# Three low parts of the mixing stage on GpSimd instead of VectorE, each behind the cast that follows a root

## The chip, the cores and the metric

The kernel runs on the eight cores of one Trainium2 chip. Each core takes 128 of the 1024 rows and all weights, and no core talks to another. Each core has five engines with their own instruction streams, tied by semaphores: TensorE (PE) for products, VectorE (DVE) and ScalarE (ACT) for elementwise work, GpSimd (POOL), and SyncE (SP), which here issues the loads. The time is device time of the slowest core in microseconds. Before the change the median of three runs is 457.01 us (456.75 to 457.49).

## The reference

`x` is 1024 x 2048; four tables give each row 4 x 4 strengths. What matters here is the middle, the mixing of four complex states per row, and the measurement behind it:

```python
R = jnp.einsum('bnd,ned->bne', attn_r, int_Wr) - jnp.einsum('bnd,ned->bne', attn_i, int_Wi)
I = jnp.einsum('bnd,ned->bne', attn_r, int_Wi) + jnp.einsum('bnd,ned->bne', attn_i, int_Wr)
...
phase = jnp.arctan2(Ii * Rj - Ri * Ij, Ri * Rj + Ii * Ij)
f = jnp.cos(phase) * strength[..., None]
sup_r = jnp.einsum('bijd,bjd->bd', f, R)
sup_i = jnp.einsum('bijd,bjd->bd', f, I)
...
mr = sup_r @ meas_Mr.T - sup_i @ meas_Mi.T
mi = sup_r @ meas_Mi.T + sup_i @ meas_Mr.T
amp = jnp.sqrt(mr ** 2 + mi ** 2)
```

Ahead of it stand two encoders (2048 x 2048 twice each) and attention over the four states, behind it a layer with a norm and three dense layers. All is fp32. The cosine of the phase between states i and j is the dot product of the two complex numbers over the product of their lengths, so the kernel needs lengths, their inverses and products, and no arctangent.

## The kernel before

Weights come in 177 chunks of 128x1024 fp32 (512 KB), in the order of `STREAM`, by DMA from SP's queue into a ring (`raw_ring`). TensorE multiplies in three passes, so each chunk is split: a high part, a cast by ScalarE (`highs`, L465), and a low part, the full chunk less its high part (`lows`, helper `low_part`, L131), mostly by VectorE. Chunks in `PLAIN` aren't split. `pool_splits(c)` names the chunks whose low part GpSimd makes: before the change the first four of the mixing weights (`EARLY_SPLIT`) and all from the third measurement chunk on. A consumer waits by `wait_low` for a count on the semaphore of the engine that makes it. A chunk's buffer for the parts comes free when TensorE has used the chunk five before it, and its raw buffer is loaded anew once the low part is made.

The mixing stage (`INT`, 16 chunks, here chunks 0 to 15) has four chunks for each state n: two of the real weights, two of the imaginary. TensorE computes states 0, 1, 2 in whole (`mix`), state 3 in two halves of the columns (`side`), the first half over all four of its chunks 12 to 15, then the second. Next to it, for each state m from 0 to 2, ScalarE copies the result out (`mixed_out`), squares it, later takes the root (`length`, L601) and flags zeros (L602), and then casts the next chunks. VectorE adds the squares (`length2`, L888), makes low parts, multiplies earlier states' unit vectors by this state (`early_dot`: a product `couple` over both parts, L908, and the addition of its two halves, L910), inverts the length (`inverse_length`, L892), makes the unit vector (L898) and cosines (L917), and makes low parts again. State 0 has no early dot, state 1 has one (with state 0), state 2 has two. State 3 is done in halves: `last_products` (L926), `last_dots` (L933), half an inverse (L892) and `last_cosines` (L941).

When `mix` is through, TensorE sums strengths times cosines: `add_zeros` (L1318), `add_weights` (L1326) for the early couples, then for the last ones of each half, with a part of another layer's product between (`top_x_product`, L1230). VectorE weighs the states with these sums (`weighted`, L949), TensorE turns and adds them (`superpose`, L1337), and the four measurement chunks follow.

Each engine runs its own list in a written order; nothing is reordered. On VectorE the low parts stand where `lows(until)` is called between the steps above, on ScalarE the casts by `highs(until)`, on GpSimd all low parts in one row behind its part in attention.

Of the kernel before, what the change touches and what calls it, by code (L numbers as in the profile page):

```python
# [54 lines left out]
FIRST = {name: sum(n for _, n in STREAM[:i]) for i, (name, _) in enumerate(STREAM)}  # L55
# [18 lines left out]
EARLY_SPLIT = range(FIRST["INT"], FIRST["INT"] + 4)  # L74
# [24 lines left out]
    return c < ENCODERS and c % 8 == 0  # L99


def pool_splits(c):

    if c < ENCODERS:
        return False
    if c < FIRST["MEAS"] + 2:
        return c in EARLY_SPLIT
    return True


def lows_through(c):

    return sum(i not in PLAIN and pool_splits(i) == pool_splits(c) for i in range(c + 1))
# [15 lines left out]
def low_part(engine, lo, full, hi):  # L129

    return engine.tensor_tensor(lo, full, hi.bitcast(F32), ALU.subtract)  # L131


def tower(nc, xT, w_all, ident_d, mask_d, vec_d, b1_d, att_b_d, rows_d, ids, tbl_0, tbl_1, tbl_2, tbl_3, y_d):
    tables = [tbl_0, tbl_1, tbl_2, tbl_3]

    with ExitStack() as ctx:
# [56 lines left out]
        def w_raw(c):  # L194
            return slot_of(raw_ring, raw_more, RAW, RAW_SLOT[c])

        def w_hi(c):
            if c in EARLY_SPLIT:
                return hi_early[:, c - EARLY_SPLIT[0]]
            return slot_of(hi_ring, hi_more, SPLIT, SPLIT_SLOT[c])  # L200

        def w_lo(c):
            if c in EARLY_SPLIT:
                return lo_early[:, c - EARLY_SPLIT[0]]
            return slot_of(lo_ring, lo_more, SPLIT, SPLIT_SLOT[c])
# [89 lines left out]
        for j in range(PAIRS):  # L295
            for part in "RI":
                if j == 0:
                    OUTPUTS += [((f"V_{part}", g), FIRST[f"V_{part}"] + 2 if g == G - 1 else None) for g in range(G)]
                c = FIRST[f"QK{j}_{part}"]
# [6 lines left out]
        OUTPUTS += [(("INT_SIDE", 0), None), (("INT_SIDE", 1), FIRST["TOPX_B"]), (("TOP", 1), FIRST["TOP1"])]  # L306
        OUTPUTS += [(("MEAS_R", 0), None), (("MEAS_I", 0), FIRST["MEAS"] + 4)]
        NTH = {name: i for i, (name, _) in enumerate(OUTPUTS)}

        OWN_BANK = {("WO_R", DT - 1): 6, ("WO_I", 0): 7}  # L310
# [14 lines left out]
        def wait_output(engine, *name):  # L325

            nth = NTH[name]
            released = OUTPUTS[nth][1]
            if released is None:
                engine.wait_ge(tile_done, sum(r is None for _, r in OUTPUTS[:nth + 1]))  # L330
            else:
                engine.wait_ge(w_used, released)
# [24 lines left out]
        def wait_low(engine, c):  # L357

            engine.wait_ge(w_lo_pool if pool_splits(c) else w_lo_dve, lows_through(c))

        def wait_high(engine, c):

            engine.wait_ge(w_hi_dve if vector_rounds(c) else w_hi_act, highs_through(c))
# [18 lines left out]
        @block.sync  # L382
        def _(sp):
            def load(c):
                before = RAW_BEFORE[c]
                if before in PLAIN:
                    sp.wait_ge(w_used, before + 1)
                elif before is not None:
                    wait_low(sp, before)
                sp.dma_start(w_raw(c), w_all[c]).then_inc(w_in[RAW_SLOT[c]], 16)  # L390

            for q in range(4):
                sp.dma_start(pre[:, q * D:(q + 1) * D], xT[:, q * D:(q + 1) * D]).then_inc(x_in[q], 16)
                load(q)
            for c in range(4, FIRST["QK1_R"]):
                load(c)

            sp.wait_ge(w_used, FIRST["L2_R"])
            sp.dma_start(x_again[:].rearrange("p k b -> p (k b)"), xT).then_inc(x_again_in, 16)
            for c in range(FIRST["QK1_R"], FIRST["MEAS"] + 4):  # L400
                load(c)

            sp.wait_ge(w_used, FIRST["TOPX_B"])
            sp.dma_start(rows[:], rows_d.partition_broadcast(P)).then_inc(rows_in, 16)
            for c in range(FIRST["MEAS"] + 4, CHUNKS):
                load(c)
            sp.wait_ge(y_made, 1)
            sp.dma_start(y_d.rearrange("b o -> o b"), y[:]).then_inc(y_stored, 16)
            sp.wait_ge(y_stored, 16)


        @block.gpsimd
        def _(pool):
            done = [0]

            def lows(until):
                for c in range(done[0], until):
                    if pool_splits(c) and c not in PLAIN:
                        wait_high(pool, c)
                        low_part(nc.gpsimd, w_lo(c), w_raw(c), w_hi(c)).then_inc(w_lo_pool, 1)  # L420
                done[0] = until

            nc.gpsimd.memset(ones[:], 1.0).then_inc(consts_set, 1)
            nc.gpsimd.memset(ones_column[:], 1.0).then_inc(consts_set, 1)
            nc.gpsimd.memset(eps_ln[:], LN_EPS).then_inc(consts_set, 1)
            nc.gpsimd.memset(eps_mag[:], MAG_EPS / HD).then_inc(consts_set, 1)
            nc.gpsimd.memset(tiny[:], TINY_LENGTH ** 2).then_inc(consts_set, 1)
            nc.gpsimd.memset(one[:], 1.0).then_inc(consts_set, 1)
            lows(8)
            pool.wait_ge(ids_in, 16)  # L430
            for f in range(N):
                pool.indirect_dma_start(
                    out=strength[:, f * N:(f + 1) * N], out_offset=None, in_=tables[f],
                    in_offset=bass.IndirectOffsetOnAxis(ap=idx[:, f:f + 1].bitcast(U32), axis=0),
                ).then_inc(gathered, 16)
            lows(ENCODERS)
            pool.wait_ge(mask_in, 16)

            def spread(j):

                pool.wait_ge(wts_made, j + 1)
                if j:
                    pool.wait_ge(turned, PAIR_TURNS + 4 * (j - 1) + 2)
                nc.gpsimd.tensor_tensor(wbd[:].rearrange("p q (m b) -> p (q m) b", m=N),  # L444
                                        mask[:].unsqueeze(1).broadcast_to([P, QG * N, GB]),
                                        wts[:].rearrange("p q m -> p (q m)").unsqueeze(2)
                                        .broadcast_to([P, QG * N, GB]), ALU.mult).then_inc(wbd_made, 1)

            for j in range(PAIRS):
                spread(j)  # L450
            lows(FIRST["MEAS"])
            pool.wait_ge(weights_added, len(EARLY) + 3)
            lows(CHUNKS)

# [620 lines left out]
        def _(pe):  # L1075
# [330 lines left out]
            for p, (a, _) in enumerate(COUPLES):  # L1406
                pe.wait_ge(zero_made, a + 1)
                for side in range(2):
                    add_zeros(p, side)
# [155 lines left out]
```

## Time and profile before

| what | us |
|---|---|
| median of three runs | 457.01 |
| the profiled execution: its time | 454.7 |
| its span, slowest core (core 1) | 452.6 |
| spans of the eight cores | 446.0 to 452.6 |
| TensorE busy | 427.3 |
| VectorE busy | 321.4 |
| ScalarE busy | 286.9 |
| GpSimd busy | 29.1 |

The span runs from the first to the last instruction of one core; the profiled execution's time is 2.1 us above it. Busy time of TensorE is modelled from pipelined matmuls, so its end is read from where the next one starts. The mixing stage lies between 346 and 393 us of the span, the sums of the cosines reach to 412.

### The profile page before, as it was taken

How to read it: one execution, taken by the hardware profiler on the slowest of the kernel's cores; microseconds unless marked ns; L12 is line 12 of the kernel's file. 1: busy time of each engine (PE TensorE's matmuls, PEld its weight loads, DVE VectorE, ACT ScalarE, POOL GpSimd, SP SyncE). 2: the span in 40 equal slices, each digit the busy share in tenths (PEclk: the TensorE clock that was granted, in tenths of full speed). 3: DMA queues.
4: the chain of work that ended last, by engine and by line, in shares of the span. 5: the costliest groups of instructions: out<-in, count | busy, mean ns of one | idle time of the engine just before them, and what ended most of it. 6: DMA issues, size and time to landing. Idle time of an engine off the chain costs nothing.

```text
span 452.6 us, 5238 instructions; the slowest of 8 cores (446.0 to 452.6 us)
## 1 busy us (share of the span) xinstructions
PE 427.3 (94%) x1932; PEld 335.4 (74%) x1932; DVE 321.4 (71%) x382; ACT 286.9 (63%) x410; POOL 29.1 (6%) x24
## 2 busy tenths in 40 slices
PE   1899997899999999999999999998999999999997
PEld 0567775577787788887688878886788887988846
DVE  2788875986959999989833376778676389996121
ACT  2665658869689987666754647757878575241232
POOL 2200000000000000000000001101181000004000
PEclk9999999589999999999999999999999999999999
DMA  7999999997999999999992231002446234425120
GB/s 213 342 333 346 344 304 331 354 316 242 289 333 302 327 342 337 328 321 336 298 320 93 68 118 48 0 1 94 151 176 184 94 125 153 135 77 175 58 93 0
DMA packets 27228, 96.20 MB, mean 213 GB/s; under 512 B 3650, under 2 KB 3779, under 8 KB 27075
## 3 DMA queue, kind: packets, MB, share of 16 engines
q1 hardware_dynamic: 26354, 95.69, 64.3%
q8 instruction: 15, 0.25, 0.2%
q10 hardware_dynamic: 722, 0.17, 0.2%
q0 software_dynamic: 128, 0.01, 0.1%
q14 instruction: 9, 0.07, 0.1%
HBM read 95.86 MB, written 0.00 MB: 212 GB/s over the span
## 4 chain that ended last, share of the span: by engine, by line
PE 53%; DMA 19%; DVE 13%; ACT 7%; issue 5%; SPq 2%; POOL 0%; ACTq 0%
PE bank L124 13%; PE bank L126 12%; PE bank L125 12%; DMA raw_more<-w_all 12%; DMA raw_ring<-w_all 7%; DVE lo_ring L131 7%; ACT hi_ring L465 3%; PE bank L1230 2%; PE bank L1326 2%; PE bank L1197 2%; PE bank L1337 2%; PE bank L1140 1%; PE bank L1216 1%; PE bank L1318 1%; SPq L390 1%
## 5 line engine op out<-in xcount | busy, mean ns | idle before, releaser
L131 DVE TENSOR_TENSOR lo_ring<-raw_ring,hi_ring 128x1024 fp32r<-128x1024 f32 x86 | 105.1, 1239 | 26.0 <-ACT hi_ring L465 25.3
L465 ACT CAST hi_ring<-raw_ring 128x1024 fp32r<-128x1024 f32 x80 | 82.9, 1051 | 30.8 <-DMA raw_ring<-w_all 20.9
L131 DVE TENSOR_TENSOR lo_ring<-raw_more,hi_ring 128x1024 fp32r<-128x1024 f32 x36 | 43.2, 1222 | 4.0 <-ACT hi_ring L465 3.4
L124 PE MATMUL bank<-hi_ring,x_hi 128*128 128x512 f32 x92 | 39.0, 424 | 6.3 <-DVE lo_ring L131 6.2
L465 ACT CAST hi_ring<-raw_more 128x1024 fp32r<-128x1024 f32 x32 | 33.2, 1050 | 14.2 <-DMA raw_more<-w_all 11.8
L124 PE MATMUL bank<-hi_ring,h_hi 128*128 128x512 f32 x92 | 36.9, 402 | 0.3 <-DVE lo_ring L131 0.2
L126 PE MATMUL bank<-hi_ring,x_lo 128*128 128x512 f32 x92 | 37.3, 405 | 0.0
L125 PE MATMUL bank<-lo_ring,x_hi 128*128 128x512 f32 x92 | 37.2, 404 | 0.0
L126 PE MATMUL bank<-hi_ring,h_lo 128*128 128x512 f32 x92 | 36.3, 395 | 0.0
L125 PE MATMUL bank<-lo_ring,h_hi 128*128 128x512 f32 x92 | 36.3, 394 | 0.0
L124 PEld LDWEIGHTS bank<-hi_ring,x_hi 128*128 128x128 f32 x92 | 18.1, 196 | 18.1 <-DVE lo_ring L131 8.6
L131 DVE TENSOR_TENSOR lo_more<-raw_ring,hi_more 128x1024 fp32r<-128x1024 f32 x22 | 26.5, 1222 | 3.4 <-ACT hi_more L465 3.2
L444 POOL TENSOR_TENSOR wbd<-mask,wts 128x1024 f32<-128x1024 f32 x4 | 7.7, 1913 | 305.6 <-DVE wts L864 305.6
L124 PE MATMUL bank<-s_hi,hi_ring 128*128 128x512 f32 x64 | 26.1, 407 | 0.0
L126 PE MATMUL bank<-s_hi,lo_ring 128*128 128x512 f32 x64 | 25.3, 395 | 0.0
L125 PE MATMUL bank<-s_lo,hi_ring 128*128 128x512 f32 x64 | 25.2, 394 | 0.0
L465 ACT CAST hi_more<-raw_ring 128x1024 fp32r<-128x1024 f32 x20 | 20.7, 1051 | 6.2 <-DMA raw_ring<-w_all 6.2
L124 PE MATMUL bank<-hi_ring,a_hi 128*128 128x512 f32 (+1 forms) x64 | 21.8, 341 | 0.9 <-DVE lo_ring L131 0.8
L126 PE MATMUL bank<-hi_ring,a_lo 128*128 128x512 f32 (+1 forms) x64 | 21.6, 338 | 0.0
L125 PE MATMUL bank<-lo_ring,a_hi 128*128 128x512 f32 (+1 forms) x64 | 21.6, 338 | 0.0
L126 PEld LDWEIGHTS bank<-hi_ring,x_lo 128*128 128x128 f32 x92 | 17.9, 194 | 4.4
L124 PEld LDWEIGHTS bank<-hi_ring,h_hi 128*128 128x128 f32 x92 | 17.3, 188 | 4.9 <-DVE lo_ring L131 1.2
(195 smaller groups left out, 934.0 us busy)
## 6 DMA issues: line engine op xcount, KB each, us to landing
raw_ring<-w_all SPq DMA_DIRECT2D x127, 512.0 KB, 8.9
raw_more<-w_all SPq DMA_DIRECT2D x50, 512.0 KB, 11.9
pre<-xT SPq DMA_DIRECT2D x4, 256.0 KB, 6.5
x_again<-xT SPq DMA_DIRECT2D x1, 1024.0 KB, 10.7
rows<-rows_given SPq DMA_DIRECT2D x1, 768.0 KB, 4.5
ident<-ident_given ACTq DMA_DIRECT2D x1, 64.0 KB, 8.4
strength<-tbl,idx POOLq DMA_INDIRECT x4
vec<-vec_given ACTq DMA_DIRECT2D x1, 48.0 KB
```

The lines of the kernel that those rows point to most:

```text
L124: nc.tensor.matmul(out, s_hi, m_hi, start=start, stop=False, skip_group_check=shared_bank)
L125: nc.tensor.matmul(out, s_hi, m_lo, start=False, stop=False, skip_group_check=shared_bank)
L126: return nc.tensor.matmul(out, s_lo, m_hi, start=False, stop=stop, skip_group_check=shared_bank)
L131: return engine.tensor_tensor(lo, full, hi.bitcast(F32), ALU.subtract)
L390: sp.dma_start(w_raw(c), w_all[c]).then_inc(w_in[RAW_SLOT[c]], 16)
L444: nc.gpsimd.tensor_tensor(wbd[:].rearrange("p q (m b) -> p (q m) b", m=N), mask[:].unsqueeze(1).broadcast_to([P, QG * N, GB]), wts[:].rear ...
L465: nc.scalar.copy(w_hi(c), w_raw(c)).then_inc(w_hi_act, 1)
L1140: tr = nc.tensor.transpose(turn_bank(i)[:, t * P:(t + 1) * P], of[:, t * P:(t + 1) * P], ident[:])
L1197: mm = nc.tensor.matmul(bank[6 + g % 2][:, h * 2 * P:(h + 1) * 2 * P], qs[:, j % 2, h, g * P:(g + 1) * P], ks[:, j % 2, h, :, g], start=Tr ...
L1230: mm = nc.tensor.matmul(mm_bank("TOP", half)[:], x_again[:, k], w_raw(TOPX[q])[:, kc * D:(kc + 1) * D], start=k == parts[0] * KC, stop=k = ...
L1326: mm = nc.tensor.matmul(weight_bank(j, side), diag[:, d], factor[:, p, SIDES[side]], start=False, stop=p == in_bank[-1], skip_group_check= ...
L1337: mm = nc.tensor.matmul(sup_bank[side][:, t * P:(t + 1) * P], mixed[:, j, part, at_column:at_column + P], ident[:], start=j == 0 and t == ...
```

## The change

Three more chunks are made by GpSimd: number 10 and 14 of the mixing weights, and the first measurement chunk. They are the chunks that ScalarE casts right behind the root and the zero flags of state 0, 1 and 2. GpSimd's list up to its wait for the sums reaches one chunk further, so that the first measurement chunk stands ahead of that wait. Casts, loads and TensorE's list are as before.

```diff
+BESIDE_RECIPROCALS = [FIRST["INT"] + 10, FIRST["INT"] + 14, FIRST["MEAS"]]
+
+
 def pool_splits(c):
...
     if c < FIRST["MEAS"] + 2:
-        return c in EARLY_SPLIT
+        return c in EARLY_SPLIT or c in BESIDE_RECIPROCALS
     return True
...
             for j in range(PAIRS):
                 spread(j)
-            lows(FIRST["MEAS"])
+            lows(FIRST["MEAS"] + 1)
             pool.wait_ge(weights_added, len(EARLY) + 3)
             lows(CHUNKS)
```

The changed kernel's lines are numbered 3 higher from `pool_splits` on (L131 is L134). In the lists that follow, `lo_ring` is the low part of a chunk, `inv` the inverse length, `couple` and `factor` the dot product and its sum.

VectorE, from the unit vector of state 0 to the sum of squares of state 2. Before:

```order
L131 TENSOR_TENSOR lo_ring<-raw_ring,hi_ring 128x1024 x3
L888 TENSOR_TENSOR unit<-unit 128x512
L131 TENSOR_TENSOR lo_ring<-raw_ring,hi_ring 128x1024
L908 TENSOR_TENSOR couple<-unit,mixed 128x1024
L910 TENSOR_TENSOR factor<-couple 128x512
L892 RECIPROCAL inv<-inv 128x512
L898 TENSOR_TENSOR unit<-mixed,inv 128x1024
L917 SCALAR_TENSOR_TENSOR factor<-factor,inv 128x512
L131 TENSOR_TENSOR lo_ring<-raw_ring,hi_ring 128x1024 x2
L888 TENSOR_TENSOR unit<-unit 128x512
```

VectorE at the same place now:

```order
L134 TENSOR_TENSOR lo_ring<-raw_ring,hi_ring 128x1024 x2
L891 TENSOR_TENSOR unit<-unit 128x512
L134 TENSOR_TENSOR lo_ring<-raw_ring,hi_ring 128x1024
L911 TENSOR_TENSOR couple<-unit,mixed 128x1024
L913 TENSOR_TENSOR factor<-couple 128x512
L895 RECIPROCAL inv<-inv 128x512
L901 TENSOR_TENSOR unit<-mixed,inv 128x1024
L920 SCALAR_TENSOR_TENSOR factor<-factor,inv 128x512
L134 TENSOR_TENSOR lo_ring<-raw_ring,hi_ring 128x1024
L891 TENSOR_TENSOR unit<-unit 128x512
```

The low part of chunk 10 is gone from the first row and that of chunk 14 from the last but one, where chunk 15 alone is left.

VectorE, from the second dot of state 2 to the first half of state 3. Before:

```order
L908 TENSOR_TENSOR couple<-unit,mixed 128x1024
L910 TENSOR_TENSOR factor<-couple 128x512
L892 RECIPROCAL inv<-inv 128x512
L898 TENSOR_TENSOR unit<-mixed,inv 128x1024
L917 SCALAR_TENSOR_TENSOR factor<-factor,inv 128x512 x2
L131 TENSOR_TENSOR lo_ring<-raw_ring,hi_ring 128x1024
L926 TENSOR_TENSOR last_couple<-unit,mixed 128x1536
```

VectorE there now:

```order
L911 TENSOR_TENSOR couple<-unit,mixed 128x1024
L913 TENSOR_TENSOR factor<-couple 128x512
L895 RECIPROCAL inv<-inv 128x512
L901 TENSOR_TENSOR unit<-mixed,inv 128x1024
L920 SCALAR_TENSOR_TENSOR factor<-factor,inv 128x512 x2
L929 TENSOR_TENSOR last_couple<-unit,mixed 128x1536
```

The low part of the first measurement chunk between the cosines (L917) and the last products (L926) is gone.

GpSimd, from its DMAs to the end. Before:

```order
L432 DMA strength<-tbl,idx 128x4 x4
L444 ISA
L444 TENSOR_TENSOR wbd<-mask,wts 128x1024 x4
L131 TENSOR_TENSOR lo_early<-raw_ring,hi_early 128x1024 x4
L131 TENSOR_TENSOR lo_ring<-raw_ring,hi_ring 128x1024 x2
```

GpSimd now, from its DMAs to the end:

```order
L435 DMA strength<-tbl,idx 128x4 x4
L447 ISA
L447 TENSOR_TENSOR wbd<-mask,wts 128x1024 x4
L134 TENSOR_TENSOR lo_early<-raw_ring,hi_early 128x1024 x4
L134 TENSOR_TENSOR lo_ring<-raw_ring,hi_ring 128x1024 x5
```

Of the five low parts of the last row, the first three are new: chunks 10, 14 and the first measurement chunk, each behind its cast only; the wait for the sums stands ahead of the fourth.

## Rows read from the trace of the kernel before

**Rows 1.** The page, busy us (share of the span) xinstructions
```profile
PE 427.3 (94%) x1932; PEld 335.4 (74%) x1932; DVE 321.4 (71%) x382; ACT 286.9 (63%) x410; POOL 29.1 (6%) x24
```
**Rows 2.** Busy time by stretch: length, each engine's us (xinstructions), clock, DMA
```profile
380.00:390.00 10.00, 9.09 (x74) 8.67 (x73) 9.77 (x11) 5.41 (x8) 0.00 (x0) 1.00 0.35 112
390.00:400.00 10.00, 10.00 (x56) 8.39 (x55) 9.97 (x9) 1.62 (x4) 0.00 (x0) 1.00 0.23 79
400.00:410.00 10.00, 10.00 (x44) 8.06 (x43) 9.79 (x11) 3.32 (x4) 2.20 (x1) 1.00 0.17 55
```
**Rows 3.** Timeline of TensorE and its loads: start, us, engine, what, [idle before, releaser]
```profile
382.82 0.28 PE L126 MATMUL bank<-hi_ring,a_lo 128*128 128x256 f32 x1
...
383.92 0.36 PE L124 MATMUL bank<-hi_ring,a_hi 128*128 128x256 f32 x1 [0.82 <-DVE lo_ring L131]
...
384.96 0.39 PE L124 MATMUL bank<-hi_ring,a_hi 128*128 128x256 f32 x1
...
408.84 0.19 PEld L1326 LDWEIGHTS bank<-factor,diag 128*128 128x128 f32 x1 [0.24 <-DVE factor L941]
...
409.27 2.75 PE L1326 MATMUL bank<-factor,diag 128*128 128x256 f32 x12
```
**Rows 4.** Timeline of VectorE, 365 to 409 us
```profile
365.26 3.35 DVE L892 RECIPROCAL inv<-inv 128x512 f32<-128x512 f32 x1 [0.81 <-ACT inv L601]
...
368.64 1.23 DVE L898 TENSOR_TENSOR unit<-mixed,inv 128x1024 f32<-128x1024 f32 x1
...
374.42 1.23 DVE L131 TENSOR_TENSOR lo_ring<-raw_ring,hi_ring 128x1024 fp32r<-128x1024 f32 x1 [0.54 <-ACT hi_ring L465]
375.56 1.22 DVE L908 TENSOR_TENSOR couple<-unit,mixed 128x1024 f32<-128x1024 f32 x1
376.82 0.69 DVE L910 TENSOR_TENSOR factor<-couple 128x512 f32<-128x512 f32 x1
377.43 3.35 DVE L892 RECIPROCAL inv<-inv 128x512 f32<-128x512 f32 x1
...
382.55 2.35 DVE L131 TENSOR_TENSOR lo_ring<-raw_ring,hi_ring 128x1024 fp32r<-128x1024 f32 x2
...
387.50 1.23 DVE L908 TENSOR_TENSOR couple<-unit,mixed 128x1024 f32<-128x1024 f32 x1
388.76 0.69 DVE L910 TENSOR_TENSOR factor<-couple 128x512 f32<-128x512 f32 x1
...
395.10 1.22 DVE L131 TENSOR_TENSOR lo_ring<-raw_ring,hi_ring 128x1024 fp32r<-128x1024 f32 x1
396.23 1.75 DVE L926 TENSOR_TENSOR last_couple<-unit,mixed 128x1536 f32<-128x1536 f32 x1
...
407.69 0.96 DVE L941 SCALAR_TENSOR_TENSOR factor<-factor,inv 128x768 f32<-128x768 f32 x1
```
**Rows 5.** Timeline of GpSimd's low parts
```profile
328.24 5.71 POOL L131 TENSOR_TENSOR lo_early<-raw_ring,hi_early 128x1024 fp32r<-128x1024 f32 x2
...
330.57 3.38 POOL L131 TENSOR_TENSOR lo_early<-raw_ring,hi_early 128x1024 fp32r<-128x1024 f32 x1
...
335.90 2.40 POOL L131 TENSOR_TENSOR lo_early<-raw_ring,hi_early 128x1024 fp32r<-128x1024 f32 x1 [1.95 <-ACT hi_early L465]
...
407.80 3.07 POOL L131 TENSOR_TENSOR lo_ring<-raw_ring,hi_ring 128x1024 fp32r<-128x1024 f32 x1 [67.14 <-PE bank L1326]
```
**Rows 6.** Timeline of VectorE's low parts beside GpSimd's early ones
```profile
329.33 2.38 DVE L131 TENSOR_TENSOR lo_ring<-raw_ring,hi_ring 128x1024 fp32r<-128x1024 f32 x1
...
340.19 1.54 DVE L131 TENSOR_TENSOR lo_ring<-raw_ring,hi_ring 128x1024 fp32r<-128x1024 f32 x1
```
**Rows 7.** Timeline of ScalarE's casts of the three chunks
```profile
365.75 1.03 ACT L465 CAST hi_ring<-raw_ring 128x1024 fp32r<-128x1024 f32 x1
...
375.54 1.03 ACT L465 CAST hi_ring<-raw_ring 128x1024 fp32r<-128x1024 f32 x1
...
386.78 1.04 ACT L465 CAST hi_ring<-raw_ring 128x1024 fp32r<-128x1024 f32 x1
```

## What I predict for the change

> **What bounds the kernel now.** I read the page's busy times first: TensorE is busy 94% of the span, VectorE 71%, GpSimd 6% [rows 1]. So a VectorE instruction is worth something only where TensorE waits for it. Then I read busy time by stretches of ten microseconds through the mixing stage: from 390 to 410 us TensorE has no idle time, from 380 to 390 it has 0.91 us [rows 2]. The timeline of TensorE places that gap. It is in the product of state 3, first half of the columns: the last matmul on chunks 12 and 13 starts at 382.82, the next one is due 0.12 later at 382.94, but starts at 383.92, when VectorE has made the low part of chunk 14. Six matmuls later it waits again, until 384.96, for chunk 15 [rows 3]. Six matmuls at 0.12 us would have put that start at 383.66. Those two waits are 0.98 + 0.32 = 1.3 us together. They are all of TensorE's time that low parts cost in this stage.
>
> The second place is late in the stage. The last cosines (L941, second half) end at 407.69 + 0.96 = 408.65 [rows 4]. TensorE loads its weights for their product at 408.84 and starts it at 409.27 [rows 3]. So VectorE is 0.19 us ahead there, and hardly more. A change that makes VectorE earlier by more than 0.19 us buys nothing at that place unless TensorE comes earlier too, and one that makes it later is paid for at once.
>
> **What the change does to VectorE and GpSimd.** Three subtractions of 128x1024 leave VectorE: chunks 10 and 14 of the mixing weights and chunk 0 of the measurement. Each has a pitch of 1.13 us there (395.10 to the next start at 396.23) [rows 4]. GpSimd takes 2.40 us for the same shape when nothing interferes, and was idle for the 67.14 us ahead of 407.80 [rows 5]. So it has the time. What decides is what runs on VectorE beside it, and for that the trace of before has three events.
>
> - GpSimd's first low part starts at 328.24, its second at 330.57, that is, the first ran 2.33 us undisturbed. VectorE's low part of another chunk starts at 329.33 and takes 2.38 us where 1.22 is usual: it ends at 331.71, 1.14 us after the first GpSimd instruction gave way. The second GpSimd instruction takes 3.38 us: it ends at 333.95, 2.24 us after VectorE's [rows 5, 6]. That is taking turns, not sharing: each waits out the other's whole instruction.
> - At 340.19 a VectorE low part takes 1.54 us beside GpSimd's last early one [rows 6], the same kind of wait.
> - At 407.80 GpSimd's low part takes 3.07 us, having begun while the cosines of L941 ran to 408.65; it ends 2.22 us after them [rows 4, 5].
>
> All the VectorE instructions in these waits read two operands from SBUF. What one turn costs the loser is thus: a waiting GpSimd instruction ends 2.24 us after VectorE's, a waiting VectorE instruction ends its own time less 0.08 after GpSimd's.
>
> **The three places, one by one.** GpSimd can start when ScalarE's cast is done, and I put its lag at 0.1 us (an estimate; TensorE's at 384.96 is 0.06 behind its low part).
>
> Chunk 10: the cast ends at 365.75 + 1.03 = 366.78 [rows 7]. VectorE is in the reciprocal of state 0, from 365.26 to 368.61 [rows 4]. GpSimd runs to 366.88 + 2.40 = 369.28, so the unit vector, due at 368.64, loses about 0.6 us. That is covered twice: the low part that is gone gives back 1.13, and VectorE idled 0.54 us before chunk 13 at 374.42 waiting for its cast. Price: nothing. Whether a reciprocal, with one operand, gets in the way of GpSimd is seen in no row of before. From below it costs nothing; from above GpSimd waits until 368.61 and ends at 370.85, the unit vector at 372.0 instead of 369.87, and the two low parts behind it leave the sum of squares of state 1, and with it ScalarE's root, late by up to 0.7 us. I take nothing.
>
> On this the Trainium skill, SBUF — State Buffer, "Who interferes with whom", says that a VectorE instruction with at most one SBUF input, outside the two-port modes, doesn't contend with GpSimd, while one with two SBUF inputs does, and the first to issue keeps the shared ports for its whole instruction. By the first half the reciprocal is free; by the second half the next two places cost what is worked out below, 1.8 us in all. The turns at 329.33 and 330.57 agree with the second half; no run here shows the first.
>
> Chunk 14: here the cast is not followed by the reciprocal. It ends at 375.54 + 1.03 = 376.57 [rows 7], while VectorE multiplies state 0 by state 1 (375.56 to 376.78, two operands); then comes the addition of that product's halves (376.82, two operands), and only at 377.43 the reciprocal [rows 4]. GpSimd asks at about 376.67, before the multiplication ends and 0.15 us before the addition is issued. It takes the turn. It ends at 376.78 + 2.24 = 379.02; the addition ends at 379.02 + 0.69 - 0.08 = 379.63 instead of 377.51, 2.12 us late. VectorE's whole chain moves by that. Less the low part that is gone, everything behind is 2.12 - 1.13 = 0.99 us late. TensorE: chunk 14 is ready at 379.02, long before 382.94, and the first wait goes. But chunk 15 is still VectorE's: it starts at 382.55 + 2.12 = 384.67, ends at 385.89, and TensorE goes on at 385.94 instead of 384.96. So TensorE waits once, 2.3 us, where it waited twice for 1.3: **0.98 us late**.
>
> Measurement chunk 0: the cast ends at 386.78 + 1.04 = 387.82 [rows 7], inside the multiplication of states 1 and 2 (387.50 to 388.73), again with the addition behind it at 388.76 [rows 4]. Both engines' chains hang on the same sum of squares, so moved by 0.99 they keep their places. GpSimd has waited 0.8 us when the multiplication ends at 389.72; it ends at 391.96, the addition at 392.57 instead of 389.45, 3.12 late. The low part that no longer stands at 395.10 gives back 1.13, so all that follows, to L941, is 1.99 us late: 410.64 instead of 408.65. TensorE, 0.98 late, would load these weights at 409.82. It now loads them at 410.7 to 410.8. From there it is 1.85 to 2.0 us late, or 1.6 if the 0.43 us between load and matmul closes up. I take **1.8**. From there on TensorE and what hangs on it are one chain with nothing to absorb it. The loads on SP's queue that wait for the three low parts come no later: chunk 10 is done at 369.28, and the other two 4.4 us or more before VectorE has them now (chunk 14 at 379.02 instead of 383.7, the measurement's at 391.96 instead of 396.32).
>
> Sum: 0 + 0.98 + 0.82 = 1.8 us. The profiled execution of 454.7 us becomes 456.5. The median of the runs, 457.01, stands 2.3 us above that execution, so the forecast is 457.01 + 1.8 = 458.8, 0.4% slower.
>
> **Rivals.** A measurement of this kernel tells 0.2%, some 0.9 us, from no change: below 456.1 is faster, above 457.9 slower.
>
> - *The additions go first, at both places* (the other side). It needs GpSimd's first read to come after the addition's, at 376.82 in one place, and VectorE to be served first though GpSimd has waited 0.8 us in the other. Then GpSimd works beside the reciprocals, chunk 15 is ready at 382.55 + 1.22 = 383.77, TensorE goes on with it at 383.82 instead of 384.96, 1.14 us early, and VectorE, 2.26 us early at L941, doesn't hold it up. 457.0 - 1.1 = 455.9. For it: the margin at chunk 14 is only 0.15 us, less than a GpSimd instruction may need to get going. Against: 330.57, where GpSimd waited and then had its turn, and the addition can't ask before its own product is complete.
> - *It loses the race at chunk 14 but takes its turn at the measurement chunk.* TensorE is 1.14 us early at chunk 15; VectorE at L941 is at -1.13 + 2.12 - 1.13 = -0.14, so TensorE stops there and keeps about 0.3 us: 456.7, no difference that shows. For it: the two margins, 0.15 and 0.8 us, are far apart.
> - *The reciprocal too takes turns with GpSimd.* The price at chunk 10, up to 0.7 us, comes on top: 459.5. Nothing in the trace of before speaks for it.
> - *The change does nothing*, because the three low parts weren't late: the wait of 0.82 us at 383.92 speaks against it.
>
> **How the numbers follow.** Turns lost at both places: 0.55, its own range 458.0 (only chunk 14's turn costs) to 459.2 (load and matmul don't close up, and the lags add). One turn lost, 456.7: 0.20. None, 455.9: 0.16. The reciprocal too, 459.5: 0.05. Nothing, 457.0: 0.04. Faster by over 0.2%: 0.16; within: 0.24; slower: 0.60. The range from 455.9 to 459.6 leaves half of the fastest case and the longest tail outside.
>
> **What would show it.** In the profile after: GpSimd's third moved low part at 3 us or more instead of 2.4; the additions of L910 (L913 after) at some 2.8 us instead of 0.69, twice; one TensorE wait of about 2.3 us before chunk 15, none before chunk 14; a second before the last couples' product, released by L944. The forecast is wrong if the additions keep 0.69 us and GpSimd's low parts lie under the reciprocals, or if TensorE starts chunk 15 before 384.

## The result and the profile after

The changed kernel took 461.5 us (median of 4 runs, 461.3 to 461.7) where the kernel before, beside it on the same chip, took 457.25 us (456.75 to 457.69): ratio 1.0075, interval 1.0047 to 1.0103. A second comparison in five rounds gave 1.0077 (1.0058 to 1.0096). The ratios leave out executions in which one die showed a lower clock and a longer time; the medians of the rounds below do not. The forecast was 458.8 us, with a range of 455.9 to 459.6. The measured time lies outside that range. The sign was right and the size was not: the forecast was 1.8 us slower, the medians lie 4.2 us apart in the first comparison and 3.3 in the second, and the two ratios, on the 457.01 us that the forecast started from, say 3.4 and 3.5 us.

All line numbers are three higher now: the addition L910 is L913, the last cosines L941 are L944, the low parts L131 are L134. The page of the profile, in the columns of [rows 1]:

```profile
PE 428.4 (93%) x1932; PEld 335.5 (73%) x1932; DVE 323.5 (70%) x379; ACT 286.8 (62%) x410; POOL 36.8 (8%) x27
```

VectorE has three instructions fewer than in [rows 1], and is busy 2.1 us more. Three low parts of 1.22 us are gone, which is 3.7 us; so what is left must have become some 5.8 us longer. The timeline of VectorE says which instructions those are (core 4, the slowest; start, us, engine, line, operation; it answers to [rows 4]):

```profile
369.27 3.35 DVE L895 RECIPROCAL inv<-inv 128x512 f32<-128x512 f32 x1 [0.81 <-ACT inv L604]
372.66 1.70 DVE L901 TENSOR_TENSOR unit<-mixed,inv 128x1024 f32<-128x1024 f32 x1
...
378.43 1.23 DVE L134 TENSOR_TENSOR lo_ring<-raw_ring,hi_ring 128x1024 fp32r<-128x1024 f32 x1 [1.21 <-ACT hi_ring L468]
379.57 1.22 DVE L911 TENSOR_TENSOR couple<-unit,mixed 128x1024 f32<-128x1024 f32 x1
380.83 2.77 DVE L913 TENSOR_TENSOR factor<-couple 128x512 f32<-128x512 f32 x1
383.52 3.34 DVE L895 RECIPROCAL inv<-inv 128x512 f32<-128x512 f32 x1
...
388.64 1.22 DVE L134 TENSOR_TENSOR lo_ring<-raw_ring,hi_ring 128x1024 fp32r<-128x1024 f32 x1
...
392.46 1.23 DVE L911 TENSOR_TENSOR couple<-unit,mixed 128x1024 f32<-128x1024 f32 x1
393.72 2.77 DVE L913 TENSOR_TENSOR factor<-couple 128x512 f32<-128x512 f32 x1
...
413.58 2.35 DVE L944 SCALAR_TENSOR_TENSOR factor<-factor,inv 128x768 f32<-128x768 f32 x1
```

Four instructions grew: both additions, 0.69 to 2.77 us, the last cosines L944, 0.96 to 2.35 us, and a little, 1.23 to 1.70 us, the unit vector L901. Together that is 6.0 us. The cosines' part was not forecast. GpSimd's timeline of the same core stands beside it (it answers to [rows 5]):

```profile
370.86 2.41 POOL L134 TENSOR_TENSOR lo_ring<-raw_ring,hi_ring 128x1024 fp32r<-128x1024 f32 x1 [26.20 <-ACT hi_ring L468]
380.66 2.40 POOL L134 TENSOR_TENSOR lo_ring<-raw_ring,hi_ring 128x1024 fp32r<-128x1024 f32 x1 [7.38 <-ACT hi_ring L468]
392.85 3.09 POOL L134 TENSOR_TENSOR lo_ring<-raw_ring,hi_ring 128x1024 fp32r<-128x1024 f32 x1 [9.79 <-ACT hi_ring L468]
412.76 5.39 POOL L134 TENSOR_TENSOR lo_ring<-raw_ring,hi_ring 128x1024 fp32r<-128x1024 f32 x2 [16.83 <-PE bank L1329]
```

At 380.66 GpSimd gets in 0.17 us ahead of the addition (L913, at 380.83); it ends at 383.06, and the addition ends at 383.60. At 392.85 it waits for the multiplication, which ends at 393.69, and ends 2.25 us after it; the addition waits behind it. At 412.76 it is 0.82 us ahead of the last cosines, which end 0.78 us after the first of its two low parts would (412.76 + 2.39 = 415.15). The reciprocal at 369.27 ran beside the low part at 370.86, and neither is longer than alone.

What this does to TensorE (same core; in brackets the idle time ahead and what ended it; it answers to [rows 3]):

```profile
387.54 0.28 PE L129 MATMUL bank<-hi_ring,a_lo 128*128 128x256 f32 x1
...
389.91 0.39 PE L127 MATMUL bank<-hi_ring,a_hi 128*128 128x256 f32 x1 [2.10 <-DVE lo_ring L134]
...
397.85 5.34 PE L1321 MATMUL bank<-zero,diag 128*128 128x256 f32 x24
...
415.98 2.86 PE L1329 MATMUL bank<-factor,diag 128*128 128x256 f32 x12 [1.58 <-DVE factor L944]
```

The two waits ahead of chunks 14 and 15 have become one of 2.10 us ahead of chunk 15, and there is a second of 1.58 us, released by L944. From the restart at 389.91 to the zeroing products at 397.85 this core needs 7.94 us. Core 1 of the same execution needs 9.45 us for the same work:

```profile
383.88 0.38 PE L127 MATMUL bank<-hi_ring,a_hi 128*128 128x256 f32 x1 [2.09 <-DVE lo_ring L134]
...
393.33 5.34 PE L1321 MATMUL bank<-zero,diag 128*128 128x256 f32 x24
```

The view by stretches shows why. TensorE's clock has two levels, 1.2 and 2.4 GHz, and the granted clock says which share of the higher one it had (core 1; length, each engine's us in the order PE, PEld, DVE, ACT, POOL, then the granted clock and the DMA):

```profile
384.00:385.00 1.00, 1.00 (x6) 1.00 (x7) 1.00 (x2) 0.53 (x1) 0.00 (x0) 0.65 0.20 29
385.00:386.00 1.00, 1.00 (x6) 1.00 (x6) 0.97 (x2) 1.00 (x3) 0.00 (x0) 0.50 0.82 246
386.00:387.00 1.00, 1.00 (x7) 1.00 (x6) 0.87 (x2) 0.75 (x1) 0.18 (x1) 0.50 0.61 250
387.00:388.00 1.00, 1.00 (x8) 1.00 (x8) 0.97 (x2) 0.19 (x1) 1.00 (x1) 0.65 0.00 0
388.00:390.00 2.00, 2.00 (x19) 2.00 (x18) 2.00 (x1) 1.03 (x2) 1.90 (x1) 1.00 0.00 0
```

Behind the wait the granted clock is 0.50, which is the level of 1.2 GHz, and only from 388 on 1.00 again. TensorE is never idle in these rows, but 6 or 7 matmuls touch a microsecond instead of 9 to 11. On core 4, in the second and third microsecond after its restart, TensorE alone:

```profile
390.00:391.00 1.00, 1.00 (x9) 1.00 0.22 41
391.00:392.00 1.00, 1.00 (x11) 1.00 0.90 283
```

In this execution the clock fell on cores 1, 2, 5, 6 and 7, and held on 0, 3 and 4. On core 1, TensorE comes 2.5 us late to the last couples, and so do the sums that release GpSimd's next low part. There the cosines are first, and keep their 0.96 us (VectorE, core 1):

```profile
407.55 0.96 DVE L944 SCALAR_TENSOR_TENSOR factor<-factor,inv 128x768 f32<-128x768 f32 x1
```

and GpSimd, on the same core, comes after:

```profile
408.24 4.80 POOL L134 TENSOR_TENSOR lo_ring<-raw_ring,hi_ring 128x1024 fp32r<-128x1024 f32 x2 [18.34 <-PE bank L1329]
```

So each core pays one of two unforecast prices: the fall of the clock, or a third lost turn.

**The measure used below.** The mixing stage begins on each core when its transfers let it, and that moment lies anywhere from 356 to 367 us from one core and kernel to the next, which hides differences of a microsecond. So I measured a stretch that begins and ends at fixed points of the program: from ScalarE's table load ahead of state 0's root to VectorE's first low part of the summed states. What follows that low part takes 36.2 to 36.4 us in all kernels, on every core. In the kernel before, core 1, the table load is at

```profile
363.21 1.28 ACT L601 ACT_TABLE_LOAD   x1
```

and VectorE's low part at

```profile
416.25 0.69 DVE L131 TENSOR_TENSOR st_lo<-bank,st_hi 128x512 fp32r<-128x512 f32 x1 [1.46 <-ACT st_hi L729]
```

That is 53.04 us; all eight cores of before lie between 53.03 and 53.14. In the kernel after, core 4, ScalarE's row is

```profile
367.22 1.28 ACT L604 ACT_TABLE_LOAD   x1
```

and VectorE's is

```profile
423.06 0.69 DVE L134 TENSOR_TENSOR st_lo<-bank,st_hi 128x512 fp32r<-128x512 f32 x1 [1.46 <-ACT st_hi L732]
```

That is 55.84 us. The five cores on which the clock fell have 55.45 to 55.52, the three others 55.84 to 55.86. So the stretch is 2.4 or 2.8 us longer, where the forecast was 1.8.

### The profile page after: what moved, and what is told of

The parts are those of the page before. It is cut to its first block, busy times and chain, and to the rows that moved or that the text cites. A ratio compares the mean times of both kernels' runs of the same rounds, so it can differ in the third digit from the quotient of the medians.

```text
span 459.3 us, 5238 instructions; the slowest of 8 cores (450.9 to 459.3 us)
## 1 busy us (share of the span) xinstructions
PE 428.4 (93%) x1932; PEld 335.5 (73%) x1932; DVE 323.5 (70%) x379; ACT 286.8 (62%) x410; POOL 36.8 (8%) x27
## 4 chain that ended last, share of the span: by engine, by line
PE 47%; DVE 19%; DMA 17%; ACT 7%; issue 6%; SPq 2%; POOL 0%; DVEq 0%; ACTq 0%
DMA raw_more<-w_all 13%; PE bank L127 12%; PE bank L128 12%; PE bank L129 12%; DVE lo_ring L134 8%; DMA raw_ring<-w_all 4%; ACT hi_ring L468 3%; DVE inv L895 2%; PE bank L1200 2%; DVE lo_more L134 2%; PE bank L1340 2%; PE bank L1233 2%; PE bank L1143 1%; SPq L393 1%; PE bank L1219 1%
## 5 line engine op out<-in xcount | busy, mean ns | idle before, releaser
L134 DVE TENSOR_TENSOR lo_ring<-raw_ring,hi_ring 128x1024 fp32r<-128x1024 f32 x83 | 101.4, 1239 | 31.9 <-ACT hi_ring L468 31.2
L134 DVE TENSOR_TENSOR lo_ring<-raw_more,hi_ring 128x1024 fp32r<-128x1024 f32 x36 | 43.1, 1221 | 5.1 <-ACT hi_ring L468 4.9
L134 DVE TENSOR_TENSOR lo_more<-raw_ring,hi_more 128x1024 fp32r<-128x1024 f32 x22 | 26.4, 1221 | 1.3 <-ACT hi_more L468 1.2
L1117 PE MATMUL bank<-b,ones 1*128 1x512 f32 x16 | 10.9, 764 | 11.2 <-DMA ident<-ident_given 11.2
```

Source lines behind the costliest of these rows:

```text
L1117: nc.tensor.matmul(out, ones[:], b1[:, e * K + cb * D:e * K + (cb + 1) * D], start=True, stop=False)
```

## The experiments

The main theory, from the two traces: GpSimd and VectorE take turns on instructions with two operands in SBUF; the two additions lose theirs; the wait ahead of chunk 15 that this makes brings the clock down on some cores; and on the others GpSimd's next low part takes the turn of the last cosines. Its rivals: that the three low parts cost by their place alone, whatever runs beside them; that the fall of the clock is chance and has nothing to do with the wait; and that the last cosines are long for a reason other than GpSimd. The two additions are that of state 1 and the second one of state 2. The ratio is to the kernel before on the same chip; all other columns are of the profiled execution, the wait being idle time of TensorE.

| kernel | ratio (interval) | stretch, us | two additions, us | wait ahead of chunk 15, us | last cosines, us | cores with lower clock |
|---|---|---|---|---|---|---|
| before | | 53.03 to 53.14 | 0.69, 0.69 | none (0.82 ahead of 14) | 0.96 | 0 of 8 |
| after | 1.0075 (1.0047 to 1.0103) | 55.45 to 55.52, or 55.84 to 55.86 | 2.77, 2.77 | 2.10 | 0.96 or 2.34 | 5 of 8 |
| e1_again | 1.0077 (1.0058 to 1.0096) | 55.50 to 55.52, or 55.83 to 55.85 | 2.77, 2.77 | 2.10 | 0.96 or 2.34 | 3 of 8 |
| e8_null | 0.9998 (0.9969 to 1.0028) | 53.04 to 53.14 | 0.69, 0.69 | none (0.82 ahead of 14) | 0.96 | 0 of 8 |
| e2_dots_first | 0.9996 (0.9975 to 1.0016) | 51.90 to 51.93 | 0.69, 0.69 | none | 0.96 | 0 of 8 |
| e7_dots_again | 0.9967 (0.9939 to 0.9995) | 51.90 to 51.92 | 0.69, 0.69 | none | 0.96 | 0 of 8 |
| e3_only_14 | 1.0045 (1.0019 to 1.0070) | 53.98 to 54.01, or 55.42 to 55.51 | 2.77, 0.69 | 2.10 | 0.96 | 2 of 8 |
| e4_only_meas | 1.0038 (1.0011 to 1.0065) | 54.89 to 54.99 | 0.69, 2.77 | none (0.82 ahead of 14) | 2.33 to 2.42 | 0 of 8 |
| e5_filler | 1.0079 (1.0047 to 1.0112) | 55.83 to 55.94 | 2.77, 2.77 | 0.23 | 2.33 to 2.42 | 0 of 8 |
| e6_cos_first | 1.0039 (1.0011 to 1.0067) | 54.45 to 54.47, or 55.50 to 55.58 | 2.77, 2.76 | 2.10 | 0.96 | 4 of 8 |

**The changed kernel again, and the kernel before against itself.** No edit in either; the first is the kernel after, the second the kernel before, word for word.

> The changed kernel once more, to size the loss. Two theories of it. Turns and clock: VectorE's additions of L913 lose two turns to GpSimd, and TensorE's wait of 2.3 us is followed either by a stretch at the lower clock (about 1.5 us) or by a third lost turn, of the last cosines L944 (1.4 us); from the table load at ScalarE's root of state 0 to the first low part of the summed states (st_lo) a core takes 55.5 to 55.8 us, where the kernel before takes 53.0, so the kernel is 2.5 to 2.8 us slower, some 459.9. Rival: the change also slows the stages ahead of the mixing stage, by 1.5 us, since the first four timings differ by 4.2; then the table load comes later on all cores in every run and the time is 461.5 again.

> The kernel before, word for word, as a kernel of its own, to see what the comparison and the head scatter by themselves. If the heads only scatter: ratio 1.000 within 0.002, the stretch 53.04 to 53.14 us on all cores, table loads between 356 and 367 us. If the comparison favours the kernel before by itself (its order on the chip, its runs elsewhere), a ratio of about 1.002 shows here too.

The kernel after came out at 458.71 us against 455.42, ratio 1.0077; the kernel before at 0.9998 of itself. Both prices are there again in the first, only on other cores: the clock fell on 3, 5 and 7 this time. Core 3, on which it had held, is now among them. The record doesn't name the chip of the first execution; but in e3_only_14 below, on the same chip as e1_again and with the same wait, the clock fell on 4 and 7 and held on 3 and 5. So the two values of the stretch are no property of a core. The rival, a later table load on all cores, doesn't show: the load lies between 356.7 and 365.8 us, in the kernel before between 356.6 and 363.2, and the time is not 461.5 again. The null says that half an interval, 0.3%, is what a comparison of five rounds can miss.

**GpSimd behind the additions.** The same three low parts on the same engine, but two of them wait until the addition has been made.

```diff
+BEHIND_DOTS = {FIRST["INT"] + 14: 1, FIRST["MEAS"]: 3}
...
                         wait_high(pool, c)
+                        if c in BEHIND_DOTS:
+                            pool.wait_ge(dot_made, BEHIND_DOTS[c])
```

> GpSimd makes the same three low parts, but waits for the addition of the dot product ahead of the reciprocal (one dot for chunk 14, three for the measurement chunk), so that it works beside the reciprocals. Turn-taking: the additions are back at 0.69 us, chunk 14 is no longer waited for, chunk 15 comes 1.14 us earlier, the stretch from table load to st_lo is 51.9 us instead of 53.0: 1.1 us faster than the kernel before, 455.9 to 456.2, and no lower clock on any core. Rival, that GpSimd's low parts as such cost this (their reads of SBUF beside any VectorE work, or the semaphores): the reciprocals get longer than 3.35 us or TensorE still waits over 1 us, and the time is 457 or more.

VectorE (core 3, the slowest):

```profile
376.06 0.69 DVE L916 TENSOR_TENSOR factor<-couple 128x512 f32<-128x512 f32 x1
376.68 3.34 DVE L898 RECIPROCAL inv<-inv 128x512 f32<-128x512 f32 x1
381.80 1.22 DVE L135 TENSOR_TENSOR lo_ring<-raw_ring,hi_ring 128x1024 fp32r<-128x1024 f32 x1
...
386.88 0.69 DVE L916 TENSOR_TENSOR factor<-couple 128x512 f32<-128x512 f32 x1
387.48 3.35 DVE L898 RECIPROCAL inv<-inv 128x512 f32<-128x512 f32 x1
```

and GpSimd:

```profile
376.90 2.41 POOL L135 TENSOR_TENSOR lo_ring<-raw_ring,hi_ring 128x1024 fp32r<-128x1024 f32 x1 [8.39 <-DVE factor L916]
387.71 2.39 POOL L135 TENSOR_TENSOR lo_ring<-raw_ring,hi_ring 128x1024 fp32r<-128x1024 f32 x1 [8.40 <-DVE factor L916]
```

Both additions are back at 0.69 us, though GpSimd does the same work, from 0.84 and 0.83 us after their start. Both low parts now lie under a reciprocal, and both engines run at their undisturbed times. TensorE has no idle time left ahead of chunk 14 or 15 (chunk 15's first matmul comes 0.18 us later than due): the stretch is 51.90 to 51.93 us on all cores, 1.15 us under before on the average of the cores. So it is not the engine that costs, nor the low parts as such, but that GpSimd asks ahead of the additions.

> The kernel with GpSimd's low parts behind the dot products once more, to size its gain: the stretch was 1.14 us shorter on all eight cores (51.9), but the ratio 0.9996 with an interval from 0.9975 to 1.0016. If the head of the program (up to the table load) is not touched by the change and only scatters, the ratio is 0.9975 again within its interval, together with the first time some 0.998. Rival, that the changed kernels' heads are later by about 1 us: the ratio stays at 1.000.

The same kernel a second time gave the same stretch and 0.9967 (0.9939 to 0.9995). The first ratio, 0.9996, is no gain that can be told from none; the second is a gain by its own interval, barely. The stretch is 1.1 to 1.2 us shorter on all 16 cores of the two profiled executions, and the spans of all eight cores, averaged over the runs that the ratios use, are 0.7 and 1.4 us below those of the kernel before. It is the one version here that is ahead of both kernels in the stretch.

**One low part at a time.** The first kernel keeps chunk 14's alone on GpSimd, the second the measurement chunk's alone.

```diff
-BESIDE_RECIPROCALS = [FIRST["INT"] + 10, FIRST["INT"] + 14, FIRST["MEAS"]]
+BESIDE_RECIPROCALS = [FIRST["INT"] + 14]
```

```diff
-BESIDE_RECIPROCALS = [FIRST["INT"] + 10, FIRST["INT"] + 14, FIRST["MEAS"]]
+BESIDE_RECIPROCALS = [FIRST["MEAS"]]
```

> Of the three chunks GpSimd makes number 14 alone. Turns and clock: L913 of state 1 takes 2.77 us, TensorE waits once for 2.3 us before chunk 15 and is 0.98 us late; where the clock falls behind that wait, 1.5 us more. The last cosines come 0.99 us late with nothing given back, so they stay level with TensorE. Stretch 54.0 us on a core without the lower clock, 55.5 with it; 458.0 to 459.6. Rival, that the lower clock has to do with something else than this wait (GpSimd's work, the loads): no core shows it here, and the time is 458.0.

With chunk 14 alone, the first addition is 2.77 us, TensorE waits 2.10 us, and six cores are 0.9 us slower in the stretch: the 0.98 us of the forecast. On cores 4 and 7 the clock fell, and they are 2.4 us slower. The forecast, 54.0 and 55.5, was met. By the view by stretches, TensorE alone, core 4:

```profile
384.00:385.00 1.00, 1.00 (x7) 0.50 0.80 266
385.00:386.00 1.00, 1.00 (x6) 0.50 0.64 258
```

and core 3, where it held:

```profile
385.00:386.00 1.00, 1.00 (x11) 1.00 0.76 238
```

The two are one kernel in one execution with one wait. The fall costs 1.5 us of the stretch here (55.46 less 53.99), as much as between the two cores of the kernel after (9.45 less 7.94).

> Of the three chunks GpSimd makes the first measurement chunk alone. The two short waits of TensorE for chunks 14 and 15 stay as in the kernel before (0.98 and 0.3 us), and the clock does not fall. The second addition of state 2 (L913) takes 2.77 us, VectorE's last cosines come 1.0 us late. Turns: TensorE is not late by then, so GpSimd's next low part starts as before, 0.1 us behind the product of the layer, now ahead of L944, which waits for it and takes 2.35 us; TensorE starts the last couples 2.2 to 2.4 us late, the stretch is 55.3 us, the time 459.4. Rival, that only the turn at L913 counts: L944 keeps 0.96 us, TensorE is 0.8 us late, 457.8.

With the measurement chunk alone, there is no wait of 2.1 us and no fall of the clock on any core, but all eight have the long cosines. VectorE, core 0:

```profile
384.36 2.77 DVE L913 TENSOR_TENSOR factor<-couple 128x512 f32<-128x512 f32 x1
...
404.23 2.34 DVE L944 SCALAR_TENSOR_TENSOR factor<-factor,inv 128x768 f32<-128x768 f32 x1
```

GpSimd, core 0:

```profile
403.41 5.38 POOL L134 TENSOR_TENSOR lo_ring<-raw_ring,hi_ring 128x1024 fp32r<-128x1024 f32 x2 [16.83 <-PE bank L1329]
```

Here the addition's turn leaves VectorE 0.95 us late, so that its cosines, 0.11 us ahead of GpSimd in [rows 4, 5], come 0.82 us behind it. Against the table load the cosines end 2.3 us late, 0.95 us by the addition's turn and 1.38 by their own. The stretch is only 1.86 us longer, and not the 2.3 that was forecast: TensorE starts the product 1.75 us late (406.62 us, 47.81 behind the table load, where before has 46.06), since 0.6 us between the cosines' end and the product close up.

**TensorE kept at work in the wait.** Eight more products of 128x512, in a bank that nothing reads before it is started anew, stand between chunks 14 and 15. VectorE and GpSimd have what they had.

```diff
+FILLER = 8
...
+                        if side == 0 and part == 2 and dt == KC:
+                            hi = w_hi(c - 1)
+                            for i in range(FILLER):
+                                nc.tensor.matmul(bank[7][:], a_hi[:, part, 0, n * ROWS:(n + 1) * ROWS], hi[:, 0:D],
+                                                 start=i == 0, stop=i == FILLER - 1)
                         if dt % KC == 0:
                             wait_low(pe, c)
```

> The changed kernel with eight extra products of 128x512 on TensorE, in the place of its wait between chunks 14 and 15; they write a bank that nothing reads before it is started anew, so the result is the same. Eight take 1.9 us of the 2.3 us wait. If the lower clock on some cores comes from that wait, no core shows it now, TensorE is 0.98 us late on all, the last cosines L944 lose their turn to GpSimd on all eight (2.34 us instead of 0.96), and the stretch from table load to st_lo is 55.84 us on all. Rival, the lower clock has another cause: some of the cores still run at it between 20 and 30 us behind the table load and take 55.5.

TensorE, core 0:

```profile
381.06 2.03 PE L1280 MATMUL bank<-hi_ring,a_hi 128*128 128x512 f32 x8
383.32 0.38 PE L128 MATMUL bank<-hi_ring,a_hi 128*128 128x256 f32 x1 [0.23 <-DVE lo_ring L135]
```

and its second microsecond after the restart, by stretches, TensorE alone:

```profile
384.00:385.00 1.00, 1.00 (x11) 1.00 0.52 139
```

Chunk 15 comes as late as in the kernel after, but the clock holds on all eight cores of this execution, where it fell on 14 of 32 in the four executions with the wait. So the wait brings the fall about, not chance. The later wait of 1.58 us for the cosines was followed by no fall on the 24 cores that have it (after, e1_again, e4_only_meas, e5_filler). The kernel is no faster for that: on all cores the last cosines now take 2.34 us, and the stretch is that of the undisturbed cores of after, 55.83 to 55.94. Where one price is taken away, the other takes its place.

**The last cosines first.** The kernel after, but GpSimd's next low part waits until the last cosines are made.

```diff
             pool.wait_ge(weights_added, len(EARLY) + 3)
+            pool.wait_ge(cos_made, len(EARLY) + 2)
```

> The changed kernel, but GpSimd's last two low parts wait for the last cosines too, so that L944 can lose no turn. With the two turns at L913 alone the cosines end 47.3 us behind the table load on all cores. Without the lower clock TensorE then starts the last couples at 47.36 and the stretch is 54.45 us, 1.4 us more than the kernel before; where the clock falls behind the wait, 55.5. Rival, that something besides the turns delays the last couples: 55.8 stays on the cores without the lower clock. The time is 1.4 to 2.5 us over the kernel before.

The cosines are back at 0.96 us on all cores. VectorE, core 4:

```profile
411.72 0.96 DVE L945 SCALAR_TENSOR_TENSOR factor<-factor,inv 128x768 f32<-128x768 f32 x1
```

TensorE, core 4:

```profile
412.73 2.86 PE L1330 MATMUL bank<-factor,diag 128*128 128x256 f32 x12 [0.20 <-DVE factor L945]
```

So GpSimd's turn is what makes them long. On the four cores where the clock held, the stretch is 54.45 to 54.47 us: 1.4 us over before. That is the price of the two lost turns by themselves, the case that I had forecast, and it is smaller than the 1.8 of my sum. On the four others the clock fell, and they have 55.50 to 55.58, as in the kernel after; there TensorE never waits for the cosines.

## Why the prediction was right, and where it was wrong

The direction and the two lost turns were right, the size was not. The sum had two terms at nothing that the runs show at 1.4 and 1.5 us: the last cosines' own lost turn, and the clock behind TensorE's longer wait. Every core of the kernel after paid one of them.

- **Chunk 10 for nothing: right.** The reciprocal took 3.35 us beside GpSimd's 2.41, each as alone; in e2_dots_first twice more. The unit vector behind it (L901) lost 0.47 us to GpSimd, 1.70 instead of 1.23 us [rows 4], where some 0.6 was forecast; VectorE's wait of 1.21 us for a cast, at 378.43, covers that. The rival that the reciprocal takes turns is out. The Trainium skill, SBUF — State Buffer, "Who interferes with whom", says that a VectorE instruction with at most one SBUF input, outside the two-port modes, doesn't contend with GpSimd. The trace now agrees with that half too.
- **The turns at chunk 14 and at the measurement chunk: right in mechanism and size.** 2.77 us twice, forecast 0.69 + 2.12 = 2.81 for the first. TensorE waits once, 2.25 us from where the next matmul was due (387.54 + 0.12 to 389.91), forecast 2.3, and not at all ahead of chunk 14. Chunk 15's first matmul came 0.94 us late against the table load, forecast 0.98; e3_only_14, where the clock held, has 0.9 in the stretch.
- **"Two waits of 1.3 us become one of 2.3, price 0.98": wrong, since a wait was priced at its length alone.** What TensorE does after the wait was taken from [rows 3], where the waits before it are 0.82 and 0.32 us, at a clock of 1.00 [rows 2]. No row of before shows TensorE after a wait of 2 us in this stage, and I didn't bound that. That the clock can fall was there to be read, though: far ahead of this stage, from 79 to 94 us, the trace of before has a granted clock of 0.54 (row below). The same products took 1.5 us longer on 14 of 32 cores (9.45 instead of 7.94), and no longer on the others. At the end of the stretch that is 1.5 us in e3_only_14 and 1.05 in e6_cos_first (55.50 less 54.45), where VectorE is late as well.
- **"From there on TensorE and what hangs on it are one chain with nothing to absorb it": wrong at L944, whose duration was left at 0.96 us.** I made it 1.99 us later and asked what it does to TensorE, but not what else starts there. In [rows 4, 5] L941 starts at 407.69 and GpSimd's next low part at 407.80: a race won by 0.11 us. With GpSimd's release 0.95 us late, as TensorE is, and VectorE 1.88 late, it is a race lost by 0.82. The price is 2.35 - 0.96 = 1.4 us. The rows were both in the prediction; I had read the second only as evidence for taking turns.
- **The 0.82 us of the measurement chunk: too much.** L944 ended 1.88 us late where the clock held and the cosines went first (1.99 forecast), and the spacing of load and matmul, which I let stand in the value and closed up in the lower bound (1.6), closed up altogether: 0.05 us between the cosines' end and the product in e6_cos_first, 0.62 in [rows 3, 4]. So 1.4 instead of 1.8. This error went the other way and hid a part of the two above.
- **The sum.** Two turns 1.4; the third turn 1.4 more, which makes 2.8 where the clock holds; where it falls 0.98 + 1.5, which makes 2.4 to 2.5, the cosines being covered. Both agree with the stretches, 55.85 and 55.5 less 53.06.
- **The rival on the other side** (the additions go first, 1.1 us faster) was a right sum for another kernel: e2_dots_first, with that order forced, is 1.15 us shorter in the stretch.

**What stays open.** The ratios give 3.5 us (2.6 to 4.4 by the interval of e1_again), the stretch 2.4 to 2.8, 2.65 on the average of the cores of e1_again. The ratios go by the slowest core. Averaged over all eight cores of the runs that its ratio uses, e1_again is 2.9 us longer than before (452.24 against 449.29), by the scatter of the runs within some 0.4 us, which leaves little beside the stretch. What is left would lie ahead of the stretch, where the slowest core's start scatters from 363.2 us (before) to 367.2 (after) and 365.8 (e1_again). All instructions that the change moves lie inside the stretch, and a part of that scatter is seen far ahead of them, in every kernel, the kernel before too: between 78 and 100 us 78 of the 80 cores run at the lower clock, for a time that differs from core to core. In nine of the ten profiled executions the slowest core is one of those with the longest such time. By the view by stretches, TensorE alone, before, core 1:

```profile
79.00:94.00 15.00, 12.78 (x32) 0.54 0.99 354
```

and after, core 4:

```profile
85.00:100.00 15.00, 13.44 (x34) 0.54 0.96 305
```

Whether a remainder is real isn't shown; the intervals reach down to the stretch's figure. Why the clock falls on some cores and not on others of the same execution, after a wait of the same length, isn't settled either.

## What to carry to other kernels

When work is moved onto an idle engine that shares a resource with a busy one, look at who asks first at each place, in hundredths of a microsecond, and not only at the places that the change names: every later race that was won narrowly has to be run again with the new delays. An instruction that only waits for its data (the cast) asks at a time that nobody chose; a wait on the thing it must not overtake (the addition) cost nothing here and fixed the order. And a new wait of TensorE is priced by its length and by the clock at which the engine goes on.

## What the runs showed of the hardware that was not expected

- In an otherwise full stretch, one wait of 2.1 us on TensorE was followed by a granted clock of 0.50 for some 3 us on 14 of 32 cores, and held at 1.00 on the 18 others. With TensorE at work in the wait (0.23 us idle), and in the five executions of kernels without it, the clock fell on none of 48 in this stage. After each fall the same products took 9.35 to 9.51 us instead of 7.92 to 7.94.
- Turns went by who asked first, and for a whole instruction: an addition of 0.69 us took 2.77, a cosine product of 0.96 took 2.34, behind a GpSimd subtraction of 2.4 that began 0.17 and 0.82 us ahead of it.
- A waiting GpSimd instruction took its turn between two VectorE instructions of which the second was due 0.03 us after the end of the first (392.46 + 1.23 to 393.72).
